# Sandwich block, last stage: the bias added by VectorE instead of by matmuls, the first norm folded into the residual, y loaded in two parts

## The diff under test

The bias is no longer put into PSUM by a matmul: VectorE adds it (bob, loaded into all 128 partitions), to the copy of tiles 0 and 1 and in place in PSUM for the others, and takes the statistics of the sum. The norm of the projection isn't made by ScalarE any more: its scale goes into VectorE's residual operation, and its shift (nm1) is added to that of the last norm. PE may write banks 0 to 3 again once this residual is made (x1_ok). Quantisation of tile j-1 stands between the bias adds of tile j; the quantised values overwrite wrk, and their transposition is two transfers. y of tiles 0 and 1 is loaded in two parts, 14 heads while the last head but one runs, two heads as before; the weights w8 of the linear layer are loaded after that. The filling of the last head's gaps has a new table (o_list, o_fill) that begins with those 14 heads. Cut: buffers, semaphore names, host side.

```diff
-        self.o_fill = [min(136, max(0, 70 * (i - o_from) // (self.N - o_from)
-                                    + max(0, 7 * (i - self.N)))) for i in range(self.N + END + 1)]
-        assert self.o_fill[-1] == 136
-        self.o_done = [min(i for i in range(self.N + END) if self.o_fill[i + 1] >= 17 * jj + 17)
+        self.o_list = ([(0, n, k) for n in range(2) for k in range(LEAD)]
+                       + [(0, n, k) for n in range(2, 4) for k in range(H)]
+                       + [(1, n, k) for n in range(4) for k in range(H)])
+        path = o_path + [(self.N, 72), (self.N + 8, 128), (self.N + END, 128)]
+        self.o_fill = [0] * (path[0][0])
+        for (s0, m0), (s1, m1) in zip(path, path[1:]):
+            self.o_fill += [m0 + (m1 - m0) * i // (s1 - s0) for i in range(s1 - s0)]
+        self.o_fill.append(128)
+        assert len(self.o_fill) == self.N + END + 1
+        self.o_done = [min(i for i in range(self.N + END)
+                           if self.o_fill[i + 1] > self.o_list.index((jj // 4, jj % 4, H - 1)))
                        for jj in range(8)]
...
-         [[5, 4, 3], [0, 1, 2]], 30),
+         [[5, 4, 3], [0, 1, 2]], [(1, 0), (16, 28), (22, 30)]),
...
-         [[7, 6, 5, 4], [3, 0, 1, 2]], 46),
+         [[7, 6, 5, 4], [3, 0, 1, 2]], [(1, 0), (34, 28), (44, 30)]),
...
             NK, NQ, NC, N = pl.NK, pl.NQ, pl.NC, pl.N
 
-            def load_y(j):
+            def load_y(j, h0=0, h1=H):
 
                 c = next(c for c, (a, m) in enumerate(pl.queries) if j < a - pl.q0 + m)
                 if j >= 2:
                     w.wait_ge("o_mm", 4 * (j - 1))
                 else:
-                    w.wait_ge("s_mm", (H - 1) * N)
+                    w.wait_ge("job_mm", pl.kq_end[H - 2])
                 for i in range(4):
-                    w.wait_ge("ys%d" % i, 16 * len(range(i, (H - 1) * NC + c + 1, 4)))
-                sp.dma_start_transpose(out=yj[:, j % 2, :, :], in_=y_h[j, :, :]
+                    w.wait_ge("ys%d" % i, 16 * len(range(i, (h1 - 1) * NC + c + 1, 4)))
+                sp.dma_start_transpose(out=yj[:, j % 2, h0:h1, :],
+                                       in_=y_h[j, :, h0 * 128:h1 * 128]
                                        ).then_inc(S["yj%d" % (j % 2)], 16)
 
...
+                    sp.dma_start_transpose(out=qx(pl, j)[:, 8 * u:8 * u + 8, :],
+                                           in_=qn[:, u, 0:C // 2]
+                                           ).then_inc(S["qx%d" % (j % 2)], 16)
...
+                    if h == H - 2 and c == 1:
+                        load_y(0, 0, LEAD)
+                        load_y(1, 0, LEAD)
                     if h == H - 1 and c == 0:
-                        load_y(0)
-                        load_y(1)
+                        load_y(0, LEAD, H)
+                        load_y(1, LEAD, H)
...
+            w.wait_ge("s_mm", (H - 1) * N)
+            w.wait_ge("sq_ok", H * pl.NJ)
+            w.wait_ge("misc_mm", max(n for use, n in pl.misc.items()
+                                     if use[:2] == ("bound", H - 1)) + 1)
+            g.dma_start(out=bob[:, :], in_=bo_b).then_inc(S["bob_in"], 16)
             w.wait_ge("job_mm", pl.kq_end[H - 1])
+            for j in range(2):
+                w.wait_ge("yj%d" % j, 32)
             for n in range(4):
                 o = (3 - n) * KC * 512
                 g.dma_start(out=xT[:, o:o + KC * 512], in_=w8_p[n, :, :]
                             ).then_inc(S["w8%d" % n], 16)
...
             def o_matmul(m):
 
-                jj, k = m // 17, m % 17
-                j, n = jj // 4, jj % 4
-                job = pl.kq_end[H - 1] + jj
+                j, n, k = pl.o_list[m]
+                job = pl.kq_end[H - 1] + 4 * j + n
                 if k == 0:
                     open_job(job)
-                    if n == 0:
-                        w.wait_ge("yj%d" % j, 16)
-                    w.wait_ge("bo_ok", 1)
+                    w.wait_ge("yj%d" % j, 16)
                     w.wait_ge("wo%d" % n, 64)
-                    pe.matmul(ps[:, JOB + job % 2, :], sel2[:, :],
-                              bohl[:, n * 512:(n + 1) * 512], start=True, stop=False)
-                    return
-                mm = pe.matmul(ps[:, JOB + job % 2, :], yj[:, j, k - 1, :], wo_cols(n, k - 1),
-                               start=False, stop=(k == H))
-                if k == H:
+                if k == LEAD:
+                    w.wait_ge("yj%d" % j, 32)
+                mm = pe.matmul(ps[:, JOB + job % 2, :], yj[:, j, k, :], wo_cols(n, k),
+                               start=(k == 0), stop=(k == H - 1))
+                if k == H - 1:
                     mm.then_inc(S["o_mm"], 1)
...
                 if kind == "o":
-                    w.wait_ge("yj%d" % (j % 2), 16 * (j // 2 + 1))
+                    w.wait_ge("yj%d" % (j % 2), 16 * (j // 2 + 2))
                     if j == 2:
                         w.wait_ge("exp_ok", H * N)
                     else:
-                        w.wait_ge("ln2", j)
+                        w.wait_ge("x1_ok", j)
                     for n in range(4):
                         if j == 2 and n == 2:
                             w.wait_ge("y_ev", H * pl.NU)
-                        pe.matmul(ps[:, n, :], sel2[:, :], bohl[:, n * 512:(n + 1) * 512],
-                                  start=True, stop=False)
                         for hc in range(H):
                             mm = pe.matmul(ps[:, n, :], yj[:, j % 2, hc, :], wo_cols(n, hc),
-                                           start=False, stop=(hc == H - 1))
+                                           start=(hc == 0), stop=(hc == H - 1))
                         mm.then_inc(S["o_mm"], 1)
                 else:
...
                         w.wait_ge("y_ev", H * pl.NU)
                         w.wait_ge("misc_rd", len(pl.misc))
                         w.wait_ge("job_ev", pl.kq_end[H - 1] + 8)
                     if j == NQ - 1:
-                        w.wait_ge("ln2", NQ)
+                        w.wait_ge("x1_ok", NQ)
...
 
-            i = 0
-            for j in range(NQ):
+            def second_norm(j, i):
+                w.wait_ge("nm_c", i + 1)
+                w.wait_ge("x1_ok", j + 1)
+                if j >= 1:
+                    w.wait_ge("qx%d" % ((j - 1) % 2), 32 * ((j - 1) // 2 + 1))
+                elif pl.NK == NKM:
+                    w.wait_ge("pv_mm", H * N - N + pl.last_of(NKM - 1) + 1)
+                a.activation(wrk[:, :], x1[j % 4][:, :], AF.Identity,
+                             bias=c_nm[:, i % 4:i % 4 + 1],
+                             scale=c_rs[:, i % 4:i % 4 + 1]).then_inc(S["ln3"], 1)
+                quantize(j)
+
+            for j in range(2):
+                deviation(2 * j)
+                deviation(2 * j + 1)
+                second_norm(j, 2 * j + 1)
+            i = 4
+            for j in range(2, NQ):
                 deviation(i)
-                w.wait_ge("nm_c", i + 1)
-                if j >= 1:
-                    w.wait_ge("qn_ok", j)
-                src = ob[j][:, :] if j < 2 else ps[:, 0:4, :].rearrange("p a b -> p (a b)")
-                if j < 2:
-                    w.wait_ge("job_ev", pl.kq_end[H - 1] + 4 * j + 4)
-                if j == 0 and pl.NK == NKM:
-                    w.wait_ge("pv_mm", H * N - N + pl.last_of(NKM - 1) + 1)
-                a.activation(wrk[:, :], src, AF.Identity, bias=c_nm[:, i % 4:i % 4 + 1],
-                             scale=c_rs[:, i % 4:i % 4 + 1]).then_inc(S["ln2"], 1)
                 deviation(i + 1)
-                w.wait_ge("nm_c", i + 2)
-                w.wait_ge("x1_ok", j + 1)
-                a.activation(wrk[:, :], x1[j % 4][:, :], AF.Identity,
-                             bias=c_nm[:, (i + 1) % 4:(i + 1) % 4 + 1],
-                             scale=c_rs[:, (i + 1) % 4:(i + 1) % 4 + 1]).then_inc(S["ln3"], 1)
-                quantize(j)
-                i += 2
-                if j >= 2:
-                    last_norm(j - 2, i)
-                    i += 1
+                if j == NQ - 1:
+                    second_norm(j, i + 1)
+                last_norm(j - 2, i + 2)
+                if j < NQ - 1:
+                    second_norm(j, i + 1)
+                i += 3
             last_norm(NQ - 2, i)
             i += 1
             deviation(i)
...
-            def norm_scalars(i, tag):
+            def norm_scalars(i, tag, first=None, last=None):
+
                 w.wait_ge("sd_" + tag, i + 1)
                 b = i % 4
                 v.reciprocal(c_rs[:, b:b + 1], c_sd[:, :]).then_inc(S["rs_" + tag], 1)
                 w.wait_ge("rs_" + tag, i + 1)
-                v.tensor_scalar(c_nm[:, b:b + 1], mv[:, 0:1], c_rs[:, b:b + 1], -1.0,
-                                ALU.mult, ALU.mult).then_inc(S["nm_" + tag], 1)
-
-            def norm_end(parts, i, tag):
+                nm = c_nm[:, b:b + 1] if first is None else nm1[:, first % 4:first % 4 + 1]
```

(147 more changed lines are left out.)

## What the kernel has to compute

```python
def reference(x, Wq, bq, Wk, bk, Wv, bv, Wo, bo, weight, w_scale, bias):
    def attn(x):
        q = einsum('btc,hcd->bhtd', x, Wq) + bq[None, :, None, :]
        k = einsum('btc,hcd->bhtd', x, Wk) + bk[None, :, None, :]
        v = einsum('btc,hcd->bhtd', x, Wv) + bv[None, :, None, :]
        scores = einsum('bhtd,bhsd->bhts', q, k) * D ** -0.5
        probs = softmax(scores + causal, axis=-1)
        y = einsum('bhts,bhsd->bhtd', probs, v)
        return y.transpose(0, 2, 1, 3).reshape(Bn, Tn, H * D) @ Wo + bo
    def ffn(x):
        absmax = max(abs(x), axis=-1, keepdims=True)
        scale = maximum(absmax, 1e-7) / 127.0
        q = clip(round(x / scale), -128, 127)
        acc = einsum('bsk,nk->bsn', q, weight)
        return acc * scale * w_scale[:, 0] + bias
    x = x + layernorm(attn(layernorm(x)))
    x = x + layernorm(ffn(layernorm(x)))
    return x
```

## Where the time went without the edit

| | |
|---|---|
| median of 3 runs | 2039.09 us (2036.85 to 2040.33) |
| the profiled execution | 2035.6 us, span of its slowest core (core 1) 2034.0 us |
| even cores 0, 2, 4, 6, spans | 2020.2, 2022.9, 2031.8, 2028.2 us |
| odd cores 1, 3, 5, 7, spans | 2034.0, 2033.1, 2030.5, 2032.9 us |
| busy on core 1 | PE 96%, VectorE 38%, ScalarE 54%, GpSimd 8% |
| core 1, 1650 to 1700 us (last head) | PE busy 41.23 of 50.00 us |
| core 4, 1700 to 1800 us (last stage) | PE busy 100.00 of 100.00 us, VectorE 72.12, ScalarE 34.28 |
| VectorE adding a bias to one bank (L1054) | 690 ns, mean of 128 |
| ScalarE scaling a tile for the quantisation (L930) | 2.10 us |

### Its profile

The page is one execution under the profiler, slowest core; times in us unless marked ns, Lnnn a source line. Parts: engine busy times, 40 slices in busy tenths (PEclk is TensorE's granted clock), DMA queues, the critical chain, the costliest instruction groups (busy, mean ns, idle before and its releaser), DMA issues.

```text
span 2034.0 us, 37749 instructions; the slowest of 8 cores (2020.2 to 2034.0 us)
## 1 busy us (share of the span) xinstructions
PE 1958.1 (96%) x13100; PEld 1056.0 (52%) x13100; DVE 776.7 (38%) x1645; ACT 1090.0 (54%) x1556; POOL 156.5 (8%) x262
## 2 busy tenths in 40 slices
PE   2999999999999999999999999999999989999997
PEld 1455444444455555555555555555555545444443
DVE  3765223212223323323323332332232222677777
ACT  3865200000077777777777777777777776333332
POOL 1000000000000000000000000000000120011111
PEclk9999999999999999999999999999999999999999
DMA  7974422121122022102202202220220953443422
GB/s 238 291 259 160 97 55 57 37 60 39 37 46 50 4 50 47 34 20 47 48 6 49 47 9 45 48 42 12 48 48 6 175 190 96 107 124 115 125 90 76
DMA packets 172773, 159.39 MB, mean 78 GB/s; under 512 B 139426, under 2 KB 155810, under 8 KB 164002
## 3 DMA queue, kind: packets, MB, share of 16 engines
q1 hardware_dynamic: 163940, 119.13, 20.3%
q0 software_dynamic: 8640, 37.75, 8.5%
HBM read 136.41 MB, written 34.08 MB: 84 GB/s over the span
## 4 chain that ended last, share of the span: by engine, by line
PE 88%; DMA 3%; DVE 3%; ACT 2%; issue 2%; SPq 1%; DVEq 0%; POOL 0%; POOLq 0%; ACTq 0%
PE ps L710 29%; PE ps L697 19%; PE ps L765 13%; PE ps L745 12%; PE ps L862 6%; PE ps L846 6%; DMA xin<-x_seq 3%; PE ps L785 1%; PE tp L680 1%; ACT P L920 1%; DVE bn L1033 1%; ACT xln L883 1%; PE ps L726 1%; PE ps L732 1%; DVE kq L1069 0%
## 5 line engine op out<-in xcount | busy, mean ns | idle before, releaser
L920 ACT ACTIVATE P<-ps,negb 128x512 bf16<-128x512 f32 (+2 forms) x1344 | 851.2, 638 | 303.0 <-PE ps L745 286.9
L710 PE MATMUL ps<-xT,wqk 128*128 128x512 bf16 (+1 forms) x2816 | 797.0, 375 | 0.0
L765 PEld LDWEIGHTS ps<-v_sb,P 128*128 128x128 bf16 x4752 | 375.5, 98 | 287.6 <-issue 12.2
L765 PE MATMUL ps<-v_sb,P 128*128 128x130 bf16 x4752 | 490.0, 221 | 2.3 <-DVE P L1116 2.2
L745 PE MATMUL ps<-kq 128*128 128x512 bf16 (+2 forms) x1344 | 478.1, 356 | 10.7 <-ACT P L920 9.1
L697 PE MATMUL ps<-wv,xT 128*128 128x512 bf16 x2048 | 450.5, 381 | 0.0
L710 PEld LDWEIGHTS ps<-xT,wqk 128*128 128x128 bf16 x2816 | 275.0, 98 | 163.6 <-issue 1.9
L697 PEld LDWEIGHTS ps<-wv,xT 128*128 128x128 bf16 x2048 | 199.7, 98 | 236.8 <-issue 4.6
L1069 DVE TENSOR_SCALAR kq<-ps,bqk 128x512 bf16<-128x512 f32 (+1 forms) x176 | 129.8, 738 | 415.5 <-PE ps L710 415.2
L1054 DVE TENSOR_TENSOR vst<-ps,bvb 128x512 bf16<-128x512 f32 x128 | 88.4, 690 | 285.1 <-PE ps L697 285.1
L920 ACT ACT_TABLE_LOAD x1 | 1.3, 1283 | 333.4 <-DMA v_g<-vst 333.4
(11 more groups left out here) (82 smaller groups left out, 916.9 us busy)
## 6 DMA issues: line engine op xcount, KB each, us to landing
xin<-x_seq SPq DMA_DIRECT2D x32, 1024.0 KB, 7.5
v_g<-vst SPq DMA_DIRECT2D x128, 128.0 KB, 1.7
v_sb<-v_g SPq DMA_DIRECT2D x16, 1024.0 KB, 12.3
x<-x_seq SPq DMA_DIRECT2D x11, 1024.0 KB, 5.1
out<-x SPq DMA_DIRECT2D x10, 1024.0 KB, 3.8
stage<-wv_p SPq DMA_DIRECT2D x8, 1024.0 KB, 11.5
wqk<-wq_p POOLq DMA_DIRECT2D x16, 512.0 KB, 7.5
wqk<-wk_p POOLq DMA_DIRECT2D x16, 512.0 KB, 9.9
```

The costliest lines, as they stand in the source:

```text
L710: mm = pe.matmul(ps[:, JOB + job % 2, 0:n * 128], wqk[p][:, 0 if kind == "q" else 1, kc, :], xt_cols(pl, a, n, kc), start=(kc == 0), stop= ...
L765: mm = pe.matmul(ps[:, Y_BANK + u % YB, (t - t0) * VW:(t - t0 + 1) * VW], P[:, s % RP, t * 128:(t + 1) * 128], v_sb[h % 2][:, kt, :], star ...
L920: a.activation(P[:, s % RP, q0 * 128:m], ps[:, S_BANK + s % 2, q0 * 128:m], AF.Exp, bias=negb[:, k:k + 1], scale=SCALE).then_inc(S["exp_ok ...
```

## Measured

Change in run time: +1.1%.

The changed kernel takes 2060.16 us (median of 4 runs, 2057.24 to 2061.00), the kernel before 2039.71 us beside it: ratio 1.0109, 95% interval 1.0095 to 1.0122. It is slower by 1.1%, about 20 us.

What follows compares the result with a forecast made beforehand. PE bounds the last stage at 28.5 us a tile, then VectorE at about 29.7; some 16 us more at the end, less about 5 from the earlier start and core 4's 2.2 us lead, give about 8 us more: 2047 us, range 2024 to 2060.

Steps and rivals of the forecast that it cites:

- That VectorE becomes the bound and PE waits for it: Last stage: VectorE's round grows from 27.2 to about 29.7 us, above PE's 27.6 us, so PE waits for the residual.
- The list of what the round gains and loses: VectorE's round, last stage: 3.4 us of waits go; adds 3.2, store 1.2, scaling wait 0.9, GpSimd wait 0.6 us come.
- The sum of 29.7 us: VectorE's forecast round in the last stage: 27.2 - 3.4 + 3.2 + 1.2 + 0.9 + 0.6, about 29.7 us.
- That the first two or three tiles keep PE's pace on its slack and the rest cost 1.2 us each, 16 us in all: Even core's 19 last-stage tiles: first two or three lose nothing, the others about 1.2 us each, some 16 us more.
- That the start of the stage gives about 5 us on an even core: Last stage of an even core: earlier y loads and the start of the stage win back about 5 us.
- That the odd cores end earlier: Odd cores, with 9 tiles in the last stage, win the y wait and so end earlier; no size given.
- The strongest way to the other side: Last stage: added waits overlap, VectorE's round is 28 us or less, PE stays bound, 2026 us; faster overall had 0.28.

## Afterwards

### Why the prediction was half right

The main cause of the outcome: in the last stage VectorE's serial round, all its operations for one tile with the waits between them, grew from 27.2 us to 30.2 to 30.6 us, more than PE's work for a tile, before (28.5 us) and after (27.6 us). The stage lasts 39 us longer on an even core, of which 17 us are won back by its earlier start. Two things make up the excess, and each alone turns the result: without the four bias adds the ratio to the kernel before was 0.9943, and with all adds but the quantisation in its old place (with a buffer of its own, and half of the output bias held to make room) 0.9963, against 1.0109.

- **That VectorE becomes the bound and PE waits for it** was right. PE waited 43.4 us for VectorE in the last stage of core 4, and VectorE never for PE (11 times before).
- **The list of what the round gains and loses** was right in its terms. The adds take 0.79 us each where 0.8 was forecast, the store ahead of ScalarE's scaling waits 0.85 us (0.9), the last norm's wait grows from 1.16 to 2.35 us (2.4), the waits for GpSimd are 0.77 us (0.6). The sum of 29.7 us was 0.5 to 0.9 us short: left out was the small add of the shift with its hand-over, 0.3 to 0.6 us, and the rest lies in the other small sizes.
- **That the first two or three tiles keep PE's pace on its slack and the rest cost 1.2 us each, 16 us in all** was the step that failed: the stage of core 4 grew by 39.3 us (25.4 while PE had output projections left, 13.9 after). There was no slack: VectorE ran its long rounds from the first tile on and was still behind after PE's last matmul. The rounds grew by 2.2 us, from 28.14 to 30.35 us on average, and 18 times 2.2 us is 40 us. Of the 23 us that the forecast lacked, by estimate some 12 lie in the round itself (30.35 us for 29.7), some 6 in the kernel before, whose first rounds took 27.2 to 27.6 us and not PE's 28.5, and some 6 in the slack.
- **That the start of the stage gives about 5 us on an even core** was too little as well: it gave 17.3 us. The prediction named the earlier y loads and had no term for the later weights. Loading all of y late again cost 4 us of it (10 us with the last weights early), loading the last weights early again 18 us. With both put back the stage started 11 us later than in the kernel before, which stays open. The trace before had the room: PE of the even core waited 12.0 us for y there, while the rows ahead of the prediction show this stretch on an odd core alone.
- **That the odd cores end earlier** was wrong. They have 9 tiles and lost 6 to 14 us: the longer rounds and the 12 us at the end outweigh their earlier start.
- **The strongest way to the other side, a round of 28 us or less, PE the bound and a time of 2026 us**, was not met, but a run came near: with the quantisation in its old place the round was 28.3 to 28.7 us and the time 2027.34 us, on a chip where the kernel before is 4 us faster. PE still waited there for VectorE in 18 tiles, 11.5 us in all, and the stage was as long as before (581.6 and 581.7 us on core 4, 297.2 and 296.8 on core 1); what was won came from its earlier start, not from 0.9 us a tile.

So 8 us were forecast and 20 measured: the growth of the stage was put at 16 and was 39 us, its earlier start at 5 and was 17 us; both errors partly hid each other.

The wait that stands first in the list of waits after, PE's for the residual that gives its PSUM banks back, isn't the cause. With the banks given back by the add, ahead of the residual, that wait vanished, PE waited 40.2 us for VectorE elsewhere, VectorE's rounds stayed 30.2 to 30.6 us, and the ratio was 1.0085. Nor is it the granted clock: in that run none of the 1216 matmuls of the output projections was slow (379 ns at most, 634 in the changed kernel), and the rounds were as long.

The page "Perfetto Trace Analysis" of the Trainium skill (section "Identifying the Most-Contended Engine") takes the engine with the highest occupancy for the bottleneck; for VectorE it calls occupancy a fair measure of how near the limit it is, and for TensorE it goes not by the matmuls' busy time but by the FLOPs done and the busy share of the weight loads. In this trace VectorE's share does not show how near its limit it was: in one stretch of core 4 after the change it was busy 77% and set the pace, with PE's matmuls busy 92% and its weight loads 41%. Columns: stretch, its length, PE, weight loads, VectorE, ScalarE, GpSimd busy, granted clock, DMA share, GB/s:

```profile
1700.00:1800.00 100.00, 92.41 (x421) 41.09 (x420) 76.53 (x124) 21.76 (x20) 18.70 (x15) 0.98 0.32 95
```

The quarter of the time that VectorE is idle is for the most part its waits for ScalarE and GpSimd, which hang on its order of work: another order took away 2.27 us of them a round. The page's further advice (section "Optimization Strategies"), to work on the engines that keep PE waiting, fits what the runs showed.

### What to carry to other kernels

Price an engine by its serial round, work plus the waits its program order makes, and not by its busy share; an operation that fills another engine's time costs nothing until it is moved out of there. Before work is taken from the bounding engine and given to the next one, compare that one's round with the new bound: here 27.2 us left 0.4 us of room under 27.6, and the round grew by 3.0 to 3.4. Once another engine is the bound, the first one's slack is worth nothing, and the delay shows up again after its last instruction.

### What the runs showed of the hardware

Four loads of 2 MB weights beside two small transposing loads stretched these from 2.4 to 9.2 us, and PE's wait for them to 18.7 us; holding the weights back until the small loads had landed took it to 2.3 us, and PE did not wait for the weights. The page "DMA: Bandwidth & Descriptors" of the Trainium skill (section "Queues, rings and completion order") says that each DMA engine takes packets from its queues in turn. The longer landing time agrees with that; no run here shows how the packets were ordered.
